# Interleaving the next turn's cached attention with this turn's dense products in a fused transformer kernel

## The chip, the core and the metric

The kernel runs on one core of one Trainium2 chip. The time is the device time of one execution in microseconds; the number compared is the median of several runs. A profile is one execution recorded by the hardware profiler. In it PE is TensorE, PEld its weight loads, DVE VectorE, ACT ScalarE, POOL GpSimd and SP SyncE.

## What is computed

Input rows x are 32 sequences of 64 positions, each of 512 values, in f32. The reference, cut to its four parts:

```python
x = x + attn(cond(x, ..., k_blocks, v_blocks, block_tables, kv_lens), ...)
x = x + ffn(cond2(x, id, W, b), ...)
# cond: q, k, v from x (8 query heads, 4 key groups, 64 wide), RMS norm, rotary; new keys and
#   values are scattered into a paged cache; each query attends to the 256 positions up to its own
scores = jnp.where((kpos <= pos) & (kpos > pos - WINDOW), scores, -jnp.inf)
# attn: ordinary causal attention, 16 heads of 32, over the 64 positions, with biases, on cond's output
# cond2: out = x @ W[id] + b[id], one of 16 expert matrices for each sequence
# ffn: the 8 best rows of each sequence, by a router score, go through attention (16 heads of
#   128, 8 key heads) and a gated feed-forward; the other rows pass unchanged
```

## The kernel before, in words

**Prologue.** Sequences are taken in 16 tiles of two (128 rows). For each tile TensorE projects queries, keys and values (`project`, L552), VectorE and ScalarE normalize and rotate, and SyncE stores new keys and values to `kv_new` and turned queries to `q_turned` in HBM. The output matrix of the cached attention is then multiplied into the three input matrices of self-attention (`fold`, L590: three matrices in four parts each, a part being eight 128x512 products; L594), so that self-attention reads the cached attention's output directly.

**Turns.** The main part has 8 turns (`TURNS`) of 4 sequences (two tiles, j = 0 and 1). A turn does, in this order:

- `attend`: cached attention in 16 steps s, each one sequence and one key group. TensorE makes scores (`scores`, L631, L638, for two steps at once), VectorE adds the mask and finds the maximum (`mask_scores`, L1333), ScalarE takes the exponential with its sum (`exp_scores`, L1033), VectorE inverts the sum and multiplies (`divide_probs`, L1340, L1343), TensorE transposes (`turn_probs`, L645), ScalarE copies out of PSUM (`copy_probs`, L1039), TensorE weighs the values for two steps (`weigh_values`, L657), ScalarE copies the output into `o_t` (`copy_outputs`, L1045).
- `self_attention`: key columns (L683), query columns (L692), scores (L714), values (L723), transposes of the probabilities (L730), weighted values (L738). VectorE masks (L1366), takes the maximum (L1375) and adds biases (L1356, L1361, L1380); GpSimd subtracts the maximum (L1614); ScalarE takes the exponential (L1072); VectorE copies (L1387), sums (L1390) and normalizes (L1395).
- `project_outputs`: transposes (L749) and the output matrix (L755) for j = 0 and 1; between them the next turn's keys are transposed (`turn_keys`, L617, L627; copied by ScalarE at L1026).
- `experts`: the residual sum (VectorE, L1401) is transposed (L765, copied at L1084) and multiplied with the expert's matrix (L778); VectorE adds its bias (L1408) and makes the router score (L1412). The first four steps of the next turn are begun here (`LEAD = 4`).

Every engine has its own queue, written out by hand, and waits on counting semaphores; `Signal.at(turn, n)` is the count after the n-th event of a turn. An engine that waits holds back all behind it in its queue.

**GpSimd** (`turn`, L1603) makes masks 2 and 3, then gathers the next turn's rows by indirect DMA (`gather`, L1554, issued at L1555): for each half j three small index copies (`set_indices`, L1566, after the values of the half's present rows have been weighed), four gathers from the cache (`gather_cached`, L1575), and five gathers of rows that this call has just made (`gather_fresh`, L1580), which overwrite some of the cached ones and so wait until those have landed (L1582). TensorE's `turn_keys` waits for both kinds (L619, L620). Then GpSimd subtracts maxima, adds the output bias (L1617), makes the next turn's first two masks, and adds the output rows (L1622) after `hid` of each half.

**SyncE** (L508 to L512) loads the rows of x, the four expert matrices of 1 MB (L497) with their biases, then the next turn's turned queries (L483), and stores the results (L503, L505) when they are made.

**Epilogue.** After turn 7 the rows are picked and go through the routed block; its weights come through a ring of six slots in the arena, five of which SyncE fills during turn 7 (L518).

In a turn PSUM banks 0, 1, 6 and 7 take the scores, 2 and 3 the transposed probabilities, 4 and 5 the outputs of the cached attention; the dense products use all eight.

## Time and profile before

| what | value |
|---|---|
| median of 3 runs | 1039.94 us (1039.51 to 1041.86) |
| the profiled execution | 1041.03 us |
| its span, first to last instruction | 1039.2 us |
| mean granted clock of TensorE | 0.965 of full |
| PE, PEld busy | 929.1, 578.0 us |
| DVE, ACT, POOL busy | 566.6, 354.9, 333.0 us |
| instructions | 17542 |
| moved by DMA | 134.00 MB, 145 GB/s at the HBM over the span |

The profiled execution is a run of its own: its time is 1.8 us over its span, and 1.1 over the median. Busy times are sums over the span; work of different engines lies side by side. An f32 product is two records of TensorE, a transpose one. Starts of consecutive records of one kind give the pitch, which is less than the time of one record because products are pipelined; a row of the timeline that says x32 covers 32 such records from its start.

### The profile page before, as it was taken

The page shows a single profiled execution, that of the slowest core. Times are in us where ns is not written, and L with a number is a line of the kernel's source. Part 1 is how long each engine was busy: PE and PEld are TensorE (multiplying, and loading weights), DVE is VectorE, ACT ScalarE, POOL GpSimd, SP SyncE. Part 2 cuts the span into 40 slices and gives each one's busy share as a digit, 9 for nine tenths or more (in the row PEclk, how much of TensorE's full clock was granted, in tenths as well). Part 3 has the DMA queues.
Part 4 walks back from the last instruction along what each step waited for, and adds up shares of the span by engine and source line. Part 5 has one row for each costly group of instructions (what it writes and reads, how often), then busy time and mean ns, then how long its engine had stood idle before and what let it go on. Part 6 is the DMA issues. An engine that isn't in the chain of part 4 may idle for free.

```text
span 1039.2 us, 17542 instructions
## 1 busy us (share of the span) xinstructions
PE 929.1 (89%) x5498; PEld 578.0 (56%) x5498; DVE 566.6 (55%) x1356; ACT 354.9 (34%) x1232; POOL 333.0 (32%) x341
## 2 busy tenths in 40 slices
PE   6689799899899899899899899899897599999996
PEld 2334344367476476476476475485483245756872
DVE  6698862246446445545645644644744374713960
ACT  2243341352352362352443433433521101731100
POOL 6300035138248257356265355364321100000000
PEclk9899899999999999999999999899999699999999
DMA  5653347212281370460560650640842634004420
GB/s 192 173 172 131 125 131 241 95 56 69 73 272 39 113 246 25 150 218 15 189 186 9 228 153 3 240 143 1 270 156 91 224 141 132 30 2 161 162 81 20
DMA packets 48500, 134.00 MB, mean 129 GB/s; under 512 B 16011, under 2 KB 16107, under 8 KB 41058
## 3 DMA queue, kind: packets, MB, share of 16 engines
q1 hardware_dynamic: 30848, 97.62, 27.2%
q0 software_dynamic: 12576, 23.64, 7.7%
q10 hardware_dynamic: 5042, 12.33, 3.7%
q8 instruction: 17, 0.28, 0.1%
q14 instruction: 17, 0.14, 0.0%
HBM read 128.75 MB, written 21.55 MB: 145 GB/s over the span
## 4 chain that ended last, share of the span: by engine, by line
PE 58%; issue 10%; POOL 8%; DVE 7%; ACT 6%; DMA 2%; POOLq 0%; DVEq 0%; ACTq 0%
PE bank L778 6%; PE bank L755 5%; PE bank L845 5%; PE bank L910 5%; PE bank L657 5%; POOL arena L1555 5%; PE bank L638 4%; PE bank L594 4%; PE bank L560 4%; PE bank L645 3%; PE bank L896 3%; PE bank L932 3%; POOL arena L1614 3%; ACT arena L1039 2%; PE bank L683 2%
## 5 line engine op out<-in xcount | busy, mean ns | idle before, releaser
L560 PE MATMUL bank<-arena 128*128 128x512 f32 x256 | 121.3, 628 | 27.9 <-DVE arena L1249 19.6
L560 PEld LDWEIGHTS bank<-arena 128*128 128x128 f32 x256 | 50.2, 202 | 89.5 <-issue 87.1
L1033 ACT ACTIVATE arena<-arena 128x320 f32<-128x320 f32 x128 | 72.6, 567 | 67.0 <-DVE arena L1333 66.2
L1333 DVE CUSTOM_DVE_ANT_0 arena<-bank,arena 128x320 f32<-128x320 f32 x128 | 62.5, 490 | 56.7 <-PE bank L638 54.5
L1555 POOL DMA_INDIRECT arena<-kv_new,arena x80 | 79.8, 998 | 32.6 <-issue 22.3
L645 PE MATMUL bank<-arena 128*128 128x128 f32 x384 | 62.5, 295 | 20.9 <-DVE arena L1343 14.1
L1039 ACT COPY arena<-bank 128x384 f32<-128x384 f32 x128 | 61.1, 483 | 44.2 <-PE bank L645 44.2
L1555 POOL DMA_INDIRECT arena<-in_cache,arena x64 | 66.0, 1031 | 31.2 <-issue 17.7
L657 PE MATMUL bank<-arena 128*64 128x128 f32 x768 | 61.0, 296 | 14.7 <-ACT arena L1039 14.6
L645 PEld LDWEIGHTS bank<-arena 128*128 128x128 f32 x384 | 42.8, 146 | 55.3 <-issue 31.6
L1356 DVE TENSOR_SCALAR arena<-bank,arena 32x256 f32<-32x256 f32 x64 | 30.9, 482 | 76.1 <-PE bank L683 75.3
L1650 POOL DMA_INDIRECT out<-arena x2 | 2.0, 1007 | 216.4 <-DVE arena L1546 216.4
L1622 POOL TENSOR_TENSOR arena<-arena 128x512 f32<-128x512 f32 x16 | 24.8, 1552 | 145.1 <-DVE arena L1408 145.1
L958 ACT ACTIVATE arena<-bank 128x64 f32<-128x64 f32 x192 | 39.6, 256 | 86.4 <-PE bank L560 74.9
L1593 POOL TENSOR_SCALAR arena<-arena 128x320 f32<-128x320 f32 x32 | 45.6, 1426 | 63.4 <-DVE arena L1333 60.3
L1343 DVE TENSOR_SCALAR arena<-arena 128x320 f32<-128x320 f32 x128 | 60.1, 470 | 4.6
L657 PEld LDWEIGHTS bank<-arena 128*64 128x64 f32 x768 | 44.6, 145 | 29.3 <-issue 25.4
L683 PE MATMUL bank<-arena 128*128 128x128 f32 x512 | 60.6, 277 | 0.0
L755 PE MATMUL bank<-arena 128*128 128x512 f32 x128 | 58.9, 601 | 1.4 <-ACT arena L1079 1.4
L683 PEld LDWEIGHTS bank<-arena 128*128 128x128 f32 x512 | 58.4, 191 | 1.4 <-issue 1.4
L778 PE MATMUL bank<-arena 128*64 128x512 f32 x256 | 58.4, 598 | 0.0
L845 PE MATMUL bank<-arena 128*128 128x512 f32 x128 | 57.6, 605 | 0.0
(189 smaller groups left out, 1717.7 us busy)
## 6 DMA issues: line engine op xcount, KB each, us to landing
arena<-in_w_exp SPq DMA_DIRECT2D x32, 1024.0 KB, 8.7
xh_rows<-arena SPq DMA_DIRECT2D x16, 512.0 KB, 2.6
arena<-in_f_qkv SPq DMA_DIRECT2D x8, 1024.0 KB, 4.9
arena<-in_w_main ACTq DMA_DIRECT2D x10, 512.0 KB
arena<-in_x_t ACTq DMA_DIRECT2D x16, 256.0 KB, 2.8
kv_new<-arena SPq DMA_DIRECT2D x16, 256.0 KB, 2.2
q_turned<-arena SPq DMA_DIRECT2D x16, 256.0 KB, 2.4
arena<-q_turned SPq DMA_DIRECT2D x16, 256.0 KB, 6.7
```

Of the source, the lines that this page charges most:

```text
L560: mm = pe.matmul(bank[2 * u + part][:], x_in[:, u, k, :], w_qkv[:, k, 512 * part:512 * part + 512], start=(k == 0), stop=(k == KD - 1))
L645: mm = pe.transpose(bank[2 + s % 2][:, c * P:(c + 1) * P], pc[:, s % 8, c * P:(c + 1) * P], ident)
L657: mm = pe.matmul(bank[4 + m % 2][64 * g2:64 * g2 + 64, 0:P], kv[:, j, tile, CG * CHD + g * CHD:CG * CHD + (g + 1) * CHD], pc_t[:, (2 * m + ...
L683: mm = pe.matmul(bank[6 + m // 2][:, (m % 2) * TT + j * P:(m % 2) * TT + (j + 1) * P], w_a_k[:, k, m * P:(m + 1) * P], o_t[:, k, j * P:(j ...
L755: mm = pe.matmul(bank[j][:], oa_t[:, j, k, :], w_a_o[:, k, :], start=(k == 0), stop=(k == KD - 1))
L778: mm = pe.matmul(bank[4 + j][64 * b:64 * b + 64, :], x_t[:, j, k, b * T:(b + 1) * T], w_exp[:, 2 * j + b, k, :], start=(k == 0), stop=(k = ...
L845: mm = pe.matmul(bank[4 + use % 4][:], fh_t[:, k, n * P:(n + 1) * P], ring[:, c % RING, k, :], start=(k == 0), stop=(k == KD - 1))
L1033: nc.scalar.activation(cols, cols, ACT.Exp, bias=neg_c[:, s % 4:s % 4 + 1], scale=-1.0, accum_out=sum_c[:, s % 4:s % 4 + 1]).then_inc(expe ...
L1039: nc.scalar.copy(pc_t[:, s % 4], bank[2 + s % 2][:, 0:3 * P]).then_inc(p_cop.sem, 1)
L1333: nc.vector.tensor_tensor_reduce(out=pc[:, s % 8, b * T:b * T + SPAN], in0=bank[SCORE_BANKS[s % 4]][:, 0:SPAN], in1=mk[:, b], scale=-1.0 / ...
L1343: nc.vector.tensor_scalar(cols, cols, rec_c[:, s % 4:s % 4 + 1], None, ALU.mult).then_inc(weighed.sem, 1)
L1555: return pool.indirect_dma_start(out=dst, out_offset=None, in_=table, in_offset=bass.IndirectOffsetOnAxis(ap=idx, axis=0), bounds_check=to ...
```

## The change

Two turns d and d+1 are now in work at once. The cached attention of turn d+1 is cut into eight pairs m of two steps (`attend(t, m)`), and each pair is put between two dense products of turn d: pairs 2 to 7 of turn d+1 follow its key columns, query columns, self-attention's scores, values, transposes and weighted values, and pairs 0 and 1 of turn d+2 stand around the first expert. A pair on TensorE is the scores of pair m, the weighted values of pair m-2 and the transposes of pair m-1. Keys of half j=1 of turn d+1 are transposed after turn d's query columns, keys of half j=0 of turn d+2 within turn d's output projection. Turn 0's pairs stand between the parts of the folds; turn 7 has no pairs of another turn beside it. The loops hold two turns each, as `o_t` and `oa_t` are doubled; `k_t` and `pa_t` no longer share space, `pa_t` takes the place of `w_c_t`. Cached attention now has banks 4 to 7, the dense products 0 to 3. GpSimd's gathers are split by halves: j=1 of turn d+1 at the start of turn d, j=0 of turn d+2 after the maxima and the output bias. SyncE loads turned queries half by half. The subtraction of the maximum stays on GpSimd, a half at a time. Functions that are only moved or renamed are left out.

```diff
+        pa_t = ar.take(PT, HP, P)
+        ar.next = at
...
+        k_t = ar.take(PT, 2, 2 * SPAN)
+        o_t, oa_t = [], []
+        for _ in range(2):
+            at = ar.next
+            o_t.append(ar.take(KD, TT))
+            ar.next = at
+            oa_t.append(ar.take(PT, KD, P))
         at = ar.next
-        k_t = ar.take(PT, 2, 2 * SPAN)
+        oa = ar.take(PT, D)
         ar.next = at
...
-        LEAD = 4
-        SCORE_BANKS = (0, 1, 6, 7)
+        PAIRS_T = STEPS // 2
...
+            def turn(d, ahead):
+                if ahead >= 1:
+                    load_queries(d + 1, 1)
+                load_turn(d)
+                if ahead >= 2:
+                    load_queries(d + 2, 0)
+            with sp.Fori(0, (TURNS - 2) // 2) as i:
+                for u in range(2):
+                    turn(i * 2 + u, 2)
+                    store_turn(i * 2 + u)
+            turn(TURNS - 2, 1)
+            store_turn(TURNS - 2)
+            turn(TURNS - 1, 0)
...
+            def attend(t, m, more=True):
+                if more:
+                    scores(t, m)
+                if m >= 2:
+                    weigh_values(t, m - 2)
+                else:
+                    weigh_values(t - 1, m - 2 + PAIRS_T)
+                if m >= 1:
+                    turn_probs(t, m - 1)
+                elif m == 0:
+                    turn_probs(t - 1, PAIRS_T - 1)
...
+            def turn(d, u, ahead):
+                key_columns(d, u)
+                if ahead >= 1:
+                    attend(d + 1, 2)
+                query_columns(d, u)
+                pe.wait_ge(ka_act.sem, ka_act.at(d, 1))
+                pe.wait_ge(ka_dve.sem, ka_dve.at(d, 1))
+                if ahead >= 1:
+                    turn_keys(d + 1, 1, (0, 1), (0, 1))
+                    attend(d + 1, 3)
+                    turn_keys(d + 1, 1, (0, 1), (2,))
+                pe.wait_ge(qa_act.sem, qa_act.at(d, 1))
+                pe.wait_ge(qa_dve.sem, qa_dve.at(d, 1))
+                self_scores(d, 0)
+                if ahead >= 1:
+                    pe.wait_ge(keys_cop.sem, keys_cop.at(d + 1, 3 * PT))
+                self_scores(d, 1)
+                if ahead >= 1:
+                    attend(d + 1, 4)
+                pe.wait_ge(sa_mask.sem, sa_mask.at(d, 2))
+                values(d, u, 0)
+                values(d, u, 1)
+                if ahead >= 1:
+                    attend(d + 1, 5)
+                pe.wait_ge(sa_mask.sem, sa_mask.at(d, 4))
+                turn_self_probs(d, 0)
+                pe.wait_ge(va_cop.sem, va_cop.at(d, 2))
+                turn_self_probs(d, 1)
+                if ahead >= 1:
+                    attend(d + 1, 6)
+                weigh_self_values(d, 0)
+                weigh_self_values(d, 1)
+                if ahead >= 1:
+                    attend(d + 1, 7)
+                turn_outputs(d, 0)
+                turn_outputs(d, 1)
+                project_outputs(d, u, 0)
+                if ahead >= 2:
+                    pe.wait_ge(oa_cop.sem, oa_cop.at(d, 2))
+                    turn_keys(d + 2, 0, (2, 3), (0, 1))
+                project_outputs(d, u, 1)
+                if ahead >= 2:
+                    turn_keys(d + 2, 0, (2, 3), (2,))
+                if ahead >= 1:
+                    attend(d + 2, 0, ahead >= 2)
+                if ahead >= 2:
+                    pe.wait_ge(keys_cop.sem, keys_cop.at(d + 2, 3))
+                turn_rows_of_x(d, 0)
+                turn_rows_of_x(d, 1)
+                expert(d, 0)
+                if ahead >= 2:
+                    attend(d + 2, 1)
+                elif ahead == 1:
+                    weigh_values(d + 1, PAIRS_T - 1)
+                expert(d, 1)
             turn_queries(PAIRS - 2, 0)
             pe.wait_ge(s_weights, 16 * (WPARTS + 6))
             pe.wait_ge(s_idx, 4)
...
             fold(0, (6, 7, 0, 1), (2, 3))
+            fold(1, (2, 3, 0, 1), (0, 1))
             pe.wait_ge(q_copied.sem, q_copied.at(PAIRS, 0))
-            fold(1, (2, 3, 5, 4), (0, 1, 2, 3))
+            pe.wait_ge(s_zero, 3)
+            turn_keys(0, 0, (4, 5), (0, 1, 2))
+            turn_keys(0, 1, (5, 4), (0, 1, 2))
+            pe.wait_ge(folded_act, 1)
+            scores(0, 0)
             pe.wait_ge(folded_dve, 1)
+            fold(1, (2, 3, 0, 1), (2,))
+            pe.wait_ge(keys_cop.sem, keys_cop.at(0, 3 * PT))
+            scores(0, 1)
+            turn_probs(0, 0)
...
+            attend(0, 6)
+            attend(0, 7)
             pe.wait_ge(folded_act, 3)
             pe.wait_ge(folded_dve, 3)
+            turn_keys(1, 0, (2, 3), (0, 1))
+            turn_keys(1, 0, (2, 3), (2,))
+            attend(1, 0)
+            pe.wait_ge(keys_cop.sem, keys_cop.at(1, 3))
+            attend(1, 1)
+            with pe.Fori(0, (TURNS - 2) // 2) as i:
+                for u in range(2):
+                    turn(i * 2 + u, u, 2)
+            turn(TURNS - 2, 0, 1)
+            turn(TURNS - 1, 1, 0)
...
+            def attend(t, u, m, more=True):
+                if more:
+                    exp_scores(t, 2 * m)
+                    exp_scores(t, 2 * m + 1)
+                if m >= 2:
+                    copy_probs(t, 2 * m - 2)
+                    copy_outputs(t, u, m - 2)
+                    copy_probs(t, 2 * m - 1)
+                elif m == 1:
+                    copy_probs(t, 0)
+                    copy_outputs(t - 1, 1 - u, PAIRS_T - 1)
+                    copy_probs(t, 1)
+                else:
+                    copy_probs(t - 1, STEPS - 2)
+                    copy_outputs(t - 1, 1 - u, PAIRS_T - 2)
+                    copy_probs(t - 1, STEPS - 1)
...
+            def attend(t, m):
+                for s in (2 * m, 2 * m + 1):
+                    mask_scores(t, s)
+                for s in (2 * m, 2 * m + 1):
+                    divide_probs(t, s)
...
+            def turn(d, ahead):
+                dve.wait_ge(ka_done.sem, ka_done.at(d, 2))
                 for m in range(2):
                     for h in range(4):
                         r = slice(32 * h, 32 * h + 32)
+                        ins = nc.vector.tensor_scalar(ka_blk[r, 2 + m, :, h, :], bank[1][r, m * TT:(m + 1) * TT].rearrange("p (b t) -> p b t", b=BT),
                                                       bk[r, 2 + m:3 + m], None, ALU.add)
                 ins.then_inc(ka_dve.sem, 1)
+                if ahead >= 1:
+                    attend(d + 1, 2)
+                dve.wait_ge(qa_done.sem, qa_done.at(d, 2))
                 for m in range(2):
+                    ins = nc.vector.tensor_scalar(qa_t[:, 2 + m, :], bank[3][:, m * TT:(m + 1) * TT], bq[:, 2 + m:3 + m], None, ALU.add)
                 ins.then_inc(qa_dve.sem, 1)
+                if ahead >= 1:
+                    attend(d + 1, 3)
+                self_softmax(d, 0)
+                if ahead >= 1:
+                    attend(d + 1, 4)
+                self_softmax(d, 1)
                 for j in range(PT):
+                    add_value_bias(d, j)
+                if ahead >= 1:
+                    attend(d + 1, 5)
                 for j in range(PT):
+                    dve.wait_ge(pa_tr.sem, pa_tr.at(d, j + 1))
+                    nc.vector.tensor_copy(pa_t[:, j, 4:8].rearrange("p h n -> p (h n)"), bank[1 + 2 * j][:]).then_inc(pa_dve.sem, 1)
                 for j in range(PT):
+                    nc.vector.tensor_reduce(sum_a[:, j], pa[:, j].rearrange("p h b t -> p (h b) t"), AX.X, ALU.add).then_inc(sa_sum.sem, 1)
+                    dve.wait_ge(sa_sum.sem, sa_sum.at(d, j + 1))
+                    nc.vector.reciprocal(rec_a[:, j], sum_a[:, j]).then_inc(sa_rec.sem, 1)
+                if ahead >= 1:
+                    attend(d + 1, 6)
                 for j in range(PT):
+                    dve.wait_ge(sa_rec.sem, sa_rec.at(d, j + 1))
+                    dve.wait_ge(pva.sem, pva.at(d, j + 1))
+                    nc.vector.tensor_tensor(oa[:, j].rearrange("p (n d) -> p n d", d=AHD), bank[j][:].rearrange("p (n d) -> p n d", d=AHD),
                                             rec_a[:, j].unsqueeze(2).to_broadcast([P, AH, AHD]), ALU.mult).then_inc(oa_norm.sem, 1)
+                if ahead >= 1:
+                    attend(d + 1, 7)
                 for j in range(PT):
+                    dve.wait_ge(z_done.sem, z_done.at(d, j + 1))
+                    dve.wait_ge(x_bias.sem, x_bias.at(d, j + 1))
+                    dve.wait_ge(xh_stored[j], d * 16 + 16)
                     nc.vector.tensor_tensor(xh[:, j, 0:D], bank[j][:], xr[:, j], ALU.add).then_inc(resid.sem, 1)
+                if ahead >= 2:
+                    attend(d + 2, 0)
+                add_expert_bias(d, 0)
+                if ahead >= 2:
+                    attend(d + 2, 1)
+                route(d, 0)
+                add_expert_bias(d, 1)
+                route(d, 1)
+                dve.wait_ge(rscore.sem, rscore.at(d, PT))
+                nc.vector.tensor_copy(score[:, bass.ds(d * PT, PT)], score_t).then_inc(sc_cop.sem, 1)
...
                 make_mask(i, 0)
                 make_mask(i, 1)
-            def turn(i, more):
-                make_mask(i, 2)
-                make_mask(i, 3)
-                if more:
-                    gather_cached(i + 1, 0)
-                    gather_cached(i + 1, 1)
-                    gather_fresh(i + 1, 0)
-                    gather_fresh(i + 1, 1)
+            def add_output_bias(d):
                 for j in range(PT):
-                    pool.wait_ge(sa_max.sem, sa_max.at(i, j + 1))
-                    scores = pa[:, j].rearrange("p h b t -> p (h b) t")
-                    nc.gpsimd.tensor_tensor(scores, scores, top_a[:, j].unsqueeze(2).to_broadcast([P, 2 * HP, T]), ALU.subtract).then_inc(sa_sub.sem, 1)
+                    pool.wait_ge(x_loaded[j], d * 16 + 16)
+                    nc.gpsimd.tensor_tensor(xr[:, j], xr[:, j], bo, ALU.add).then_inc(x_bias.sem, 1)
+            def add_outputs(d):
                 for j in range(PT):
-                    pool.wait_ge(x_loaded[j], i * 16 + 16)
-                    nc.gpsimd.tensor_tensor(xr[:, j], xr[:, j], bo, ALU.add).then_inc(x_bias.sem, 1)
-                if more:
-                    first_masks(i + 1)
+                    pool.wait_ge(hid.sem, hid.at(d, j + 1))
+                    nc.gpsimd.tensor_tensor(xr[:, j], xh[:, j, 0:D], xh[:, j, D:], ALU.add).then_inc(out_add.sem, 1)
+            def turn(d, ahead):
+                if ahead >= 1:
+                    gather_cached(d + 1, 1)
+                    make_mask(d + 1, 2)
+                    gather_fresh(d + 1, 1)
+                    make_mask(d + 1, 3)
                 for j in range(PT):
-                    pool.wait_ge(hid.sem, hid.at(i, j + 1))
-                    nc.gpsimd.tensor_tensor(xr[:, j], xh[:, j, 0:D], xh[:, j, D:], ALU.add).then_inc(out_add.sem, 1)
+                    pool.wait_ge(sa_max.sem, sa_max.at(d, j + 1))
+                    rows = pa[:, j].rearrange("p h b t -> p (h b) t")
+                    nc.gpsimd.tensor_tensor(rows, rows, top_a[:, j].unsqueeze(2).to_broadcast([P, 2 * HP, T]), ALU.subtract).then_inc(sa_sub.sem, 1)
+                add_output_bias(d)
+                if ahead >= 2:
+                    gather_cached(d + 2, 0)
+                    gather_fresh(d + 2, 0)
+                    first_masks(d + 2)
+                add_outputs(d)
             pool.wait_ge(s_idx, 4)
             gather_cached(0, 0)
```

## Rows read from the trace of the kernel before

**Rows 1.** The page, part 1: busy us, share, instructions.

```profile
PE 929.1 (89%) x5498; PEld 578.0 (56%) x5498; DVE 566.6 (55%) x1356; ACT 354.9 (34%) x1232; POOL 333.0 (32%) x341
```

**Rows 2.** TensorE's timeline, first key columns of turns 0, 1, 6, 7 (start, us).

```profile
227.88 1.95 PE L683 MATMUL bank<-arena 128*128 128x128 f32 x16
...
302.74 1.50 PE L683 MATMUL bank<-arena 128*128 128x128 f32 x12
...
680.08 1.95 PE L683 MATMUL bank<-arena 128*128 128x128 f32 x16
...
753.07 1.95 PE L683 MATMUL bank<-arena 128*128 128x128 f32 x16
```

**Rows 3.** TensorE's timeline: part of the folds, then stretches of turn 3.

```profile
163.44 20.80 PE L594 MATMUL bank<-arena 128*128 128x512 f32 x48
...
434.32 1.55 PE L657 MATMUL bank<-arena 128*64 128x128 f32 x12
...
441.95 0.81 PE L638 MATMUL bank<-arena 64*128 64x320 f32 x4
442.69 0.88 PE L645 MATMUL bank<-arena 128*128 128x128 f32 x6
443.89 0.88 PE L657 MATMUL bank<-arena 128*64 128x128 f32 x12 [0.32 <-ACT arena L1039]
444.70 0.81 PE L638 MATMUL bank<-arena 64*128 64x320 f32 x4
...
460.73 7.10 PE L692 MATMUL bank<-arena 128*128 128x256 f32 x32
467.75 3.67 PE L714 MATMUL bank<-arena 128*64 128x256 f32 x32
471.26 7.08 PE L723 MATMUL bank<-arena 128*64 128x256 f32 x64
```

**Rows 4.** GpSimd's timeline, last output rows and gathers between turns 2 and 3.

```profile
430.05 1.77 POOL L1622 TENSOR_TENSOR arena<-arena 128x512 f32<-128x512 f32 x1 [2.96 <-DVE arena L1408]
...
446.31 1.11 POOL L1555 DMA_INDIRECT arena<-in_cache,arena  x1 [0.91 <-POOL arena L1571]
...
456.84 1.02 POOL L1555 DMA_INDIRECT arena<-in_cache,arena  x1 [0.89 <-POOL arena L1571]
...
473.79 1.00 POOL L1555 DMA_INDIRECT arena<-kv_new,arena  x1 [0.30 <-issue]
```

**Rows 5.** DMA issues, median us to landing; windows 432:446, 446:451, 456:475, 174:186.

```profile
arena<-in_w_exp SPq DMA_DIRECT2D x4, 1024.0 KB, 8.2
...
arena<-in_cache,arena POOLq DMA_INDIRECT x4, 6.3
...
arena<-kv_new,arena POOLq DMA_INDIRECT x10, 2.7
arena<-in_cache,arena POOLq DMA_INDIRECT x4, 3.4
...
arena<-kv_new,arena POOLq DMA_INDIRECT x4, 7.4
```

**Rows 6.** SyncE's timeline, first and last expert matrix of a turn.

```profile
434.12 0.37 SPq L497 DMA_DIRECT2D arena<-in_w_exp  x1
...
440.69 0.35 SPq L497 DMA_DIRECT2D arena<-in_w_exp  x1
```

**Rows 7.** Groups by line, forms apart, whole span: busy us, mean ns.

```profile
L1033 ACT ACTIVATE arena<-arena 128x320 f32<-128x320 f32 x128 | 72.6, 567 | 67.0 <-DVE arena L1333 66.2
L1333 DVE CUSTOM_DVE_ANT_0 arena<-bank,arena 128x320 f32<-128x320 f32 x128 | 62.5, 490 | 56.7 <-PE bank L638 54.5 <-ACT arena L1033 1.3 <-issue 0.3
L1343 DVE TENSOR_SCALAR arena<-arena 128x320 f32<-128x320 f32 x128 | 60.1, 470 | 4.6
L1033 ACT ACTIVATION_READ_ACCUMULATOR arena<-arena 128x1 f32 x128 | 24.7, 193 | 0.0
L1366 DVE SCALAR_TENSOR_TENSOR arena<-bank,arena 128x512 f32<-128x512 f32 x32 | 22.1, 690 | 3.9 <-PE bank L714 2.7
L1340 DVE RECIPROCAL arena<-arena 128x1 f32<-128x1 f32 x128 | 20.2, 157 | 4.6 <-ACT arena L1033 4.5
L1390 DVE TENSOR_REDUCE arena<-arena 128x16 f32<-128x1024 f32 x16 | 19.5, 1216 | 0.2
```

610 lines of the change are left out of this document (282 added, 328 removed).

## The prediction, made before the changed kernel was run

> **What bounds the kernel now.** I read the busy totals first: TensorE is busy 929.1 of 1039.2 us [rows 1]. A busy TensorE is not one at its peak, so next I read what one turn costs. The first product of the key columns starts at 227.88 in turn 0, at 302.74 in turn 1, at 680.08 in turn 6 and at 753.07 in turn 7 [rows 2]. So turns 1 to 5 take 377.3 us, 75.5 each. TensorE's own timeline of one turn [rows 3] shows where those go. Dense stretches follow each other at a fixed pitch: 32 query columns in 7.0 us, self-attention's scores 3.5 (467.75 to 471.26), its values 7.0. The cached attention is different. A pair of steps comes every 2.74 us (two scores of adjacent pairs, 441.95 and 444.70), and in it the copy of the probabilities is waited for; one pair costs TensorE itself 0.74 for scores, 0.65 for six transposes at a pitch of 0.11 and 0.81 for values (443.89 to 444.70), with 0.15 for changing over 2.35. At the start of a turn there is more: before 434.32 TensorE mostly waits, and then 12 value products take 1.55 us where they take 0.88 later; the scores after them slow down as much. That is the lower level of the granted clock, 1.2 GHz.
>
> All of a turn's dense work by such pitches: 8 pairs at 2.35 (18.8), key and query columns 6.9 each, self-attention's scores 3.5, values 7.0, its 16 transposes 1.75, weighted values 2.0, output projection and experts 7.0 each (a fold part of eight 128x512 products is 3.47, 20.80 for six [rows 3]), 16 small transposes 1.75, keys 2.2: 65 us. So about 10.5 of the 75.5 could be won in a turn if nothing new waited.
>
> **What the change does, and its prices.** Each pair of turn d+1 now stands between two dense products of turn d, keys of half j=1 after the query columns, keys of half j=0 of turn d+2 in the projection. Counts of products, exponentials and copies stay the same. GpSimd subtracts the maximum in the kernel before already (L1614), so that half of the description is worth nothing. What moves is who waits for whom, and for that I walk one turn. T is the end of the second expert, R the start of the keys of j=1.
>
> *The gather of half j=1.* GpSimd's queue decides. It adds the output rows of turn d-1 first, as before ending 431.82 with T at 429.1 [rows 4]: T+2.7. Only then it sets indices and starts gathering: the first gather follows about 1.4 us later (0.91 of it idle behind the index copy [rows 4]), T+4.2. Gathers go at a pitch of 1.30 (456.84 to 473.79 is 13 of them), so the fourth cached one is issued at T+8.1. The fresh rows may be gathered only when the cached ones have landed, and one mask is made meanwhile. Landing takes 3.4 us when the queues are free, but 6.3 for those issued beside the expert weights [rows 5]; fresh rows take 2.7 free and 7.4 under the weights. In the new order these gathers fall on the weights: 4 x 1 MB, issued from 434.12, T+5, the last at 440.69 [rows 6], and 8.2 each to landing [rows 5]; the gathers issued between 446 and 451 were still late, so they hold the queues from T+6 to T+20 at least. I take 7.4 for the cached rows (they go beside the weights from start to end) and 5.3 for the last fresh gather, which sees their end: cached landed T+15.5, five fresh issued T+15.8 to T+21.0, landed about T+26. TensorE is there after key columns, a pair and query columns, 0.3 + 6.9 + 2.35 + 6.9 = T+16.4. It stands behind that wait with everything of turn d that follows, self-attention first. Wait: 9.6 us. Bounds: with free queues landed at T+11.6, fresh issued T+11.9 to T+17.1, landed T+20, wait 3.6 to 4.2; with 7.4 for each, 11.7. I take 9.6 because rows [rows 5] taken beside the weights are the nearest.
>
> *The clock.* Such a gap is longer than the one that lowered it before. I price one low stretch as there: 1.55 - 0.88 = 0.67, and as much again in the scores, 1.3 us [rows 3]. Bounds 0 (the old gap is gone) and 2.6 (two stretches).
>
> *The chain of a pair between dense products.* On VectorE a pair is two masks of 0.57 (with the accumulator's read), a wait for two exponentials of 0.57 + 0.19 each, and two divisions of 0.47 with some 0.16 for the reciprocal, 3.0 us in all [rows 7]. Beside key, query, expert and first self-attention products it is hidden: those are 3.5 to 7 us. In the second half it is not. After the second maximum (about R+15.4) VectorE has value biases 4 x 0.69 (priced by L1366, the same size of tile), pair 5 (3.0), two copies 1.4, two sums with reciprocals 2.9 (1.22 each and a small step), and only then the masks of pair 6, 1.15: R+26.6. TensorE has values, pair 5, 16 transposes, pair 6 and the weighted values behind it and would ask at R+25.1: wait 1.5. The transposed probabilities of pair 5 are copied on ScalarE behind two exponentials: 1.3. Then VectorE divides, normalizes outputs and masks pair 7 (R+30.7), ScalarE does two exponentials and three copies before it copies the outputs, R+33.4; TensorE would project at R+31.1: 2.3. The gather of j=0 is issued from R+21 after subtraction and bias; its last row lands at R+37.5 with TensorE there at R+36.9: 0.6. The copy of the expert's input now stands behind keys, two exponentials and three copies: 1.9. Sum 7.6, bounds 3 (the chain overlaps better than queues taken one by one say) and 11 (GpSimd and VectorE slow each other in that stretch).
>
> A full turn: 65 + 9.6 + 1.3 + 7.6 = 83.5 against 75.5.
>
> *The ends.* In the prologue eight pairs stand between parts of the folds. The key columns started at 227.88. Now: the second part of fold 1 ends at 177.3 (163.44 and four parts of 3.47 [rows 3]), the keys of j=1 wait for the last fresh row till about 181 (it lands 2.7 after an issue near 178), then ten slots of fold part and pair, six of them with a part of 3.47, end near 222; the gather of turn 1's half j=0 can start only when pair 3 has been weighed (near 211), and then needs five pitches, a landing beside the weights, six pitches, a landing: near 230. Keys, pair 0 and pair 1 of turn 1, with nothing dense between: key columns at 238, 10 later (bounds 3 and 14). Those two pairs are work that the turn then no longer has. Turn 0's gather of j=1 has no weights beside it and starts early, so no wait and no low clock: 83.5 - 10.9 = 72.6 against 74.9, -2.3. Turns 1 to 5: 5 x 8.0 = +40. Turn 6 has no keys of j=0 nor two of the scores, one transposition and 0.6 of wait, 3.8 in all: 79.7 against 73.0, +6.7. Turn 7 carries no pair of another turn and has the same chain as before, with query biases of VectorE waited for: +0.7. SyncE's queue: the query loads are split in three and moved ahead of the weights, one DMA of 256 KB earlier than them; the first turn's weights wait for eight scored steps, needed 60 us later: 0. The first of the ring chunks now waits for the weighted values: its product is tens of us later, 0.
>
> Sum: 10 - 2.3 + 40 + 6.7 + 0.7 = +55. The profiled execution took 1041.0 with a span of 1039.2, and its median is 1039.9, so span 1094 makes a run of 1096 by that one and **1095** by the median.
>
> **A rule of the skill against that.** The Trainium skill, "DMA: Bandwidth & Descriptors", section "Queues, rings and completion order", says that each DMA engine goes round the queues that have work, a packet at a time. By that the gathers would not wait for the weights but take turns with them, and only the free-queue landing times would count. The rows differ so far: 6.3 and 7.4 us beside the weights against 3.4 and 2.7.
>
> **Rivals.**
> 1. *The gathers get through as if alone.* For it: GpSimd's 1.30 pitch is slower than the queues need, and 3.4 us stands in the rows for the same gather. Against: the rows beside the weights. The wait is then 4.2, and five turns and turn 6 lose 5.4 each: 55 - 32 = +23, 1063.
> 2. *The wait is small and the chain hidden: faster.* One mechanism: the queues of VectorE and ScalarE overlap with the dense products, so the chain's waits fall from 7.6 to near 0 in seven turns (-53, +2 left), which is about even with the gathers late and decides below: with rival 1 beside it, +23 - 53 + some 0 to 6 back, 1010 to 1016. It tips the sign once the two waits of a turn, gather and chain with the clock, are together under some 10.5 (now 18.5). For it: key, query, value, projection and expert products are all longer than 3.0. Against: the stretch after the values counted above, where VectorE is full.
> 3. *The last gather is as late as 7.4 says twice, or VectorE falls behind beside GpSimd.* Turn 86 to 87: 1110 to 1115.
> 4. *The change doesn't do what it says.* If pairs could not run ahead because the next query or key tile were freed late, turns would keep 75.5 and the prologue's 10 be lost, near 1050. The second o_t and oa_t, and k_t apart from pa_t, speak against it.
>
> **Chances.** The forecast 0.60, rival 1 0.17, rival 2 0.13 (most of it below 1038, a little even), rival 3 0.07, rival 4 0.03. The range reaches from the near side of rival 4 to the near end of rival 3, 1042 to 1110. Faster by over 0.2% (2 us, about what a measurement of this kernel can tell from no change) 0.13, within it 0.03, slower 0.84.
>
> **What would show it.** TensorE idle 8 to 11 us before the keys of j=1 in each of turns 1 to 6, ended by the DMA of the fresh rows, and none in turn 0; cached gathers of that half landing after 6 us or more, those of j=0 after 3.4; a low clock once a turn behind it; key columns first at 238 and then every 83.5; waits of TensorE for VectorE's mask of pair 6 and for ScalarE's copy of outputs. A period under 75.5 makes the forecast wrong, and a gather wait under 4 us makes its largest step wrong.

## The result and the profile after

The changed kernel takes **1129.34 us** (median of 4 runs, 1126.53 to 1136.23) against 1040.9 for the kernel before, a ratio of 1.0854 with a 95% interval of 1.0797 to 1.0911. The profiled execution took 1130.33 us with a span of 1128.5. The forecast was 1095, the range ended at 1110: the sign and the main place of the loss were as forecast, the size was too small by 34 us.

About the same work is there. TensorE is busy 927.3 us against 929.1 [rows 1], in a span that is 89 us longer. It has 256 records fewer: the key columns go as 256 products of 256 columns now, where 512 of 128 stood, so the count of products did not stay the same, as the prediction had it; the busy time shows no cost of it.

```profile
PE 927.3 (82%) x5242; PEld 572.0 (51%) x5242; DVE 556.5 (49%) x1356; ACT 349.0 (31%) x1232; POOL 335.9 (30%) x341
```

The view of waits (engine and line that waited, what for; us in total, times, longest) names the loss at once. Line 621 is the transposition of the keys, of both halves and in the prologue too:

```profile
PE bank L621 <- DMA arena<-kv_new,arena: 105.2, 14, 13.9
...
PE bank L732 <- ACT arena L1151: 9.2, 7, 1.4
...
PE bank L747 <- ACT arena L1158: 8.0, 7, 1.4
PE bank L644 <- ACT arena L1089: 7.6, 8, 1.0
PE bank L633 <- DVE arena L1421: 3.4, 7, 0.5
```

The first key columns of turns 0 to 7 (TensorE's timeline, L676) start at 246.1, 322.0, 411.0, 497.7, 585.2, 675.9, 762.4 and 842.9, where turns 0, 1, 6 and 7 stood at 227.9, 302.7, 680.1 and 753.1 [rows 2]. TensorE in turn 3:

```profile
497.68 7.20 PE L676 MATMUL bank<-arena 128*128 128x256 f32 x32
504.81 0.81 PE L633 MATMUL bank<-arena 64*128 64x320 f32 x4
...
507.07 7.10 PE L685 MATMUL bank<-arena 128*128 128x256 f32 x32
525.75 1.96 PE L621 MATMUL bank<-arena 128*128 128x128 f32 x8 [11.58 <-DMA arena<-kv_new,arena]
527.64 1.44 PE L633 MATMUL bank<-arena 64*128 64x320 f32 x4
...
553.09 0.81 PE L633 MATMUL bank<-arena 64*128 64x320 f32 x4 [0.49 <-DVE arena L1421]
554.89 0.88 PE L644 MATMUL bank<-arena 128*64 128x128 f32 x12 [0.99 <-ACT arena L1089]
...
558.76 3.71 PE L732 MATMUL bank<-arena 128*128 128x512 f32 x8 [1.31 <-ACT arena L1151]
564.96 1.09 PE L621 MATMUL bank<-arena 128*128 128x128 f32 x8 [2.49 <-DMA arena<-kv_new,arena]
...
574.72 3.66 PE L747 MATMUL bank<-arena 128*64 128x512 f32 x16 [1.18 <-ACT arena L1158]
```

The pairs themselves do what was hoped: one costs 2.26 us between key and query columns (504.81 to 507.07), where a pair took 2.74 [rows 3]. But behind the query columns TensorE stands 11.58 us for fresh rows, and the eight transposes and four scores after it run slowly: 1.96 us where eight take 1.09 at 564.96, 1.44 where four take 0.81. The granted clock over 514.0 to 525.7 was 0.72, over 525.7 to 531.0 it was 0.64, so part of both stretches at 1.2 GHz, the lower of its two levels.

GpSimd's timeline of the same turn shows why the rows are late:

```profile
498.57 1.78 POOL L1731 TENSOR_TENSOR arena<-arena 128x512 f32<-128x512 f32 x1 [4.57 <-DVE arena L1470]
...
501.62 1.11 POOL L1675 DMA_INDIRECT arena<-in_cache,arena  x1 [0.90 <-POOL arena L1691]
...
505.65 0.99 POOL L1675 DMA_INDIRECT arena<-in_cache,arena  x1 [0.30 <-issue]
...
516.55 1.10 POOL L1675 DMA_INDIRECT arena<-kv_new,arena  x1 [7.53 <-DMA arena<-in_cache,arena]
...
521.88 1.00 POOL L1675 DMA_INDIRECT arena<-kv_new,arena  x1 [0.30 <-issue]
```

The output rows come first, the four cached gathers run from 501.62 to 505.65, and the first fresh one only at 516.55: 10.9 us after the last cached issue (10.3 to 12.4 in turns 1 to 6). SyncE asks for the first expert matrix at 502.90. In the DMA view of 504 to 516, q1 (the expert weights, their biases and the rows of x) moves 3.11 MB while q0 (the gathers) moves 0.87:

```profile
q1 hardware_dynamic: 653, 3.11, 78.6%
q0 software_dynamic: 293, 0.87, 20.1%
```

### The profile page after: what moved, and what is told of

It reads as the page before. It is cut to its first block, busy times and chain, and to the rows that moved or that the text cites. A ratio compares the mean times of both kernels' runs of the same rounds, so it can differ in the third digit from the quotient of the medians.

```text
span 1128.5 us, 16667 instructions
## 1 busy us (share of the span) xinstructions
PE 927.3 (82%) x5242; PEld 572.0 (51%) x5242; DVE 556.5 (49%) x1356; ACT 349.0 (31%) x1232; POOL 335.9 (30%) x341
## 4 chain that ended last, share of the span: by engine, by line
PE 40%; issue 20%; DMA 13%; POOL 10%; DVE 5%; ACT 3%; POOLq 1%; DVEq 0%; ACTq 0%
DMA arena<-in_cache,arena 8%; POOL arena L1675 5%; PE bank L966 5%; PE bank L901 5%; DMA arena<-kv_new,arena 5%; PE bank L572 4%; PE bank L732 3%; PE bank L747 3%; PE bank L952 2%; PE bank L988 2%; PE bank L621 2%; PE bank L633 2%; PE bank L606 2%; PE bank L676 1%; PE bank L704 1%
## 5 line engine op out<-in xcount | busy, mean ns | idle before, releaser
L1421 DVE CUSTOM_DVE_ANT_0 arena<-bank,arena 128x320 f32<-128x320 f32 x128 | 58.0, 490 | 150.7 <-PE bank L633 136.6
L621 PE MATMUL bank<-arena 128*128 128x128 f32 x160 | 30.9, 339 | 105.8 <-DMA arena<-kv_new,arena 105.2
L572 PEld LDWEIGHTS bank<-arena 128*128 128x128 f32 x256 | 50.3, 202 | 88.8 <-issue 88.2
L621 PEld LDWEIGHTS bank<-arena 128*128 128x128 f32 x160 | 23.7, 174 | 118.1 <-issue 116.9
L1076 ACT COPY arena<-bank 128x512 f32<-128x512 f32 (+1 forms) x48 | 24.1, 519 | 178.6 <-PE bank L621 178.5
L1014 ACT ACTIVATE arena<-bank 128x64 f32<-128x64 f32 x192 | 39.6, 256 | 84.8 <-PE bank L572 73.7
L633 PE MATMUL bank<-arena 64*128 64x320 f32 x256 | 56.9, 523 | 7.2 <-DVE arena L1421 3.4
L676 PE MATMUL bank<-arena 128*128 128x256 f32 x256 | 57.6, 382 | 2.9 <-issue 1.9
L966 PE MATMUL bank<-arena 128*128 128x256 f32 (+1 forms) x288 | 56.2, 356 | 1.4 <-ACT arena L1203 1.4
```

What stands on the lines that cost most here:

```text
L572: mm = pe.matmul(bank[2 * u + part][:], x_in[:, u, k, :], w_qkv[:, k, 512 * part:512 * part + 512], start=(k == 0), stop=(k == KD - 1))
L621: mm = pe.transpose(bank[banks[n % 2]][:, (m - cols[0]) * P:(m - cols[0] + 1) * P], kv[:, j, tile, g * P:(g + 1) * P], ident)
L633: pe.matmul(bank[6 + g2][:, 0:SPAN], q_blk[rows, j, 2 * b + g, :], k_t[rows, j, g, b * SPAN:(b + 1) * SPAN], start=True, stop=True).then_i ...
L676: mm = pe.matmul(bank[m // 2][:, (m % 2) * TT:(m % 2 + 1) * TT], w_a_k[:, k, m * P:(m + 1) * P], o_t[u][:, k, :], start=(k == 0), stop=(k ...
L966: mm = pe.matmul(bank[(3, 4, 5, 0)[f % 4]][:, w * S + cols.start:w * S + cols.stop], ring[:, (c + w) % RING, k, (f % 4) * P:(f % 4 + 1) * ...
```

## Experiments

Theory A: the interleaving lost its time because GpSimd's gathers are asked for early and land late, and late because they share the DMA queues with 4 MB of weights. Theory B: only GpSimd's place in its queue and the 1.30 us pitch set the landing. A third question is whether the pairs' own chain costs what the gather wait would hide. Line numbers in rows of the experiments are shifted by up to three against the changed kernel.

### 1. The weights wait for the gathers

```diff
                     sp.wait_ge(hid.sem, hid.at(i, j + 1 - PT))
+                    if j == 0 and ahead >= 1:
+                        sp.wait_ge(fresh[1], (i + 1) * 80 + 80)
                     for b in range(2):
```

> The expert weights of turn d are loaded only once the fresh rows of half j=1 of turn d+1 have landed; nothing else changes. Theory A (the gathers are late because the weights hold the DMA queues beside them): the landing of the cached rows falls from about 10 us to 3.5, TensorE's wait before the keys of j=1 falls from 11.6 us a turn to 4 to 5 in turns 1 to 6, the wait in the prologue from 13.9 to about 8; total about 1129 - 45 - 6 = 1078. Theory B (GpSimd's place in its own queue and its 1.30 us pitch set the landing, the weights don't matter): wait stays at 11 to 12, total 1129.

1078.94 us, ratio 1.0379 (1.0355 to 1.0403). Theory A's number. GpSimd's timeline and the view of waits:

```profile
480.54 1.00 POOL L1677 DMA_INDIRECT arena<-in_cache,arena  x1 [0.30 <-issue]
...
485.01 1.09 POOL L1677 DMA_INDIRECT arena<-kv_new,arena  x1 [1.09 <-DMA arena<-in_cache,arena]
...
490.34 1.00 POOL L1677 DMA_INDIRECT arena<-kv_new,arena  x1 [0.30 <-issue]
```

```profile
PE bank L623 <- DMA arena<-kv_new,arena: 48.2, 14, 8.3
```

From last cached issue to first fresh one it is 4.5 us now, not 10.9; the wait before the keys of j=1 is 3.5 to 4.5 us in turns 1 to 6, the longest (the prologue's) 8.3 instead of 13.9. What is left of the wait is theory B's part, GpSimd's place. The queues are not empty even so: over 477 to 484 q1, with turned queries and rows of x, moves 0.51 MB beside 0.95 of the gathers.

### 2. The cached gathers ahead of the output rows

```diff
                 if ahead >= 1:
-                    gather_cached(d + 1, 1)
                     make_mask(d + 1, 2)
...
                     first_masks(d + 2)
+                    gather_cached(d + 2, 1)
                 add_outputs(d)
```

(and the first one behind `first_masks(1)` ahead of the loop.)

> The four cached gathers of half j=1 stand before GpSimd's output additions of the turn before instead of behind them, so they are issued about 7 us earlier, before the weights. Theory A: cached rows land in 3.5 us, the fresh gathers start about T+7 instead of T+19 and land beside the weights at T+18 to T+20 against T+16.4 where TensorE asks: wait 2 to 4 us, total about 1129 - 50 = 1079, the wait in the prologue unchanged at 14. Theory B (only the place in GpSimd's queue counts): wait falls by the 7 us that the gathers start earlier, to about 4.5, total about 1085, and cached rows still take about 10 us to land.

1087.34 us, ratio 1.0467 (1.0418 to 1.0515), above both forecasts and nearer to theory B's 1085. By the total and by the wait (2.9 to 5.5 us in turns 1 to 6, mean 4.6, where A had 2 to 4 and B about 4.5) this would be B. What separates the two is the landing. The fresh gathers follow the mask at once (the rows below), 7.5 us into the turn whose key columns start at 483.1: the cached rows had landed within 6.3 us of their last issue and not after 10, which is theory A for the cached ones. The fresh ones then lie beside the weights (SyncE asks for the first at 491.09), and from 489 to 504 q0 moves 0.36 MB against 4.42 of q1. That they hold TensorE longer than I gave them is A's mechanism too, mis-sized.

```profile
484.31 1.19 POOL L1675 DMA_INDIRECT arena<-in_cache,arena  x1 [0.30 <-issue]
485.52 2.50 POOL L1731 TENSOR_TENSOR arena<-arena 128x512 f32<-128x512 f32 x2
...
490.56 1.10 POOL L1675 DMA_INDIRECT arena<-kv_new,arena  x1
```

### 3. Both, and the output bias behind the cached gathers of j=0

```diff
-                add_output_bias(d)
                 if ahead >= 2:
                     gather_cached(d + 2, 0)
+                add_output_bias(d)
+                if ahead >= 2:
                     gather_fresh(d + 2, 0)
                     first_masks(d + 2)
```

> Both edits, and GpSimd's output bias set between the cached and the fresh gathers of half j=0. If the gather waits are what the interleaving lost: wait before the keys of j=1 0 to 1 us, before those of j=0 0 to 1 (was 1.4 to 4.0), no low clock behind them, a full turn 70 to 72 us where the kernel before has 75.5, prologue wait about 8: total 1020 to 1035, faster than the kernel before. If instead the chain of the pairs has its own cost of more than 10 us a turn that the gather wait was covering, a turn stays at 75 or more and the total at 1050 or more.

1036.45 us, ratio 0.9960 (0.9937 to 0.9983): the whole loss is gone, though the total is 1.5 us above the range I gave. So the pairs' chain did not have the 10 us a turn of its own that the second expectation asked for. The view of waits:

```profile
PE bank L734 <- ACT arena L1153: 15.6, 7, 2.4
PE bank L623 <- DMA arena<-kv_new,arena: 13.2, 5, 8.3
```

No wait is left before the keys of j=1; 9.8 of the 13.2 lie in the prologue, the other 3.4 at the keys of j=0 in three turns. A turn takes 73.3 us (73.1 to 74.5), more than the 70 to 72 expected: the copied outputs are waited for 2.4 us, and the projection behind them takes 5.40 us where the second one takes 3.61, the clock over 437 to 445 being 0.79.

```profile
438.07 5.40 PE L734 MATMUL bank<-arena 128*128 128x512 f32 x8 [2.36 <-ACT arena L1153]
443.30 1.03 PE L623 MATMUL bank<-arena 128*128 128x128 f32 x8
444.17 3.61 PE L734 MATMUL bank<-arena 128*128 128x512 f32 x8
```

### 4. The first two edits without the bias

On the kernel of experiment 3, its third edit undone:

```diff
-                if ahead >= 2:
-                    gather_cached(d + 2, 0)
                 add_output_bias(d)
                 if ahead >= 2:
+                    gather_cached(d + 2, 0)
                     gather_fresh(d + 2, 0)
```

> The first two edits without the third: GpSimd's output bias stands ahead of the cached gathers of half j=0 again. If the bias only delays the gather of j=0: TensorE's wait before those keys comes back at 1.5 to 3.5 us in six turns, the wait for the copied outputs falls back from 2.4 to 1.3 in six turns; a turn 74 to 75 us, total about 1042. If the two cancel, total 1036 as with all three.

1043.74 us, ratio 1.0019 (1.0002 to 1.0036), slower than experiment 3, whose interval ends at 0.9983. Both signs are as the first expectation had them: the wait for rows of j=0 is back (1.5 to 4.1 us in six turns), that for the copied outputs falls to 1.3.

```profile
PE bank L623 <- DMA arena<-kv_new,arena: 25.6, 8, 8.3
...
PE bank L734 <- ACT arena L1153: 9.2, 7, 1.4
```

The traces show where the extra 1.1 us of experiment 3 came from. With the output bias behind the cached gathers, GpSimd works on it just when VectorE divides pair 6, and that division takes 1.50 us, once in each of six turns; in the changed kernel, where the bias stands ahead of the gathers, none takes over 0.63, and the same in this experiment. That is the "GpSimd and VectorE slow each other" of the prediction's upper bound for the chain, seen here at 1.1 us. Experiment 3:

```profile
430.60 2.49 POOL L1728 TENSOR_TENSOR arena<-arena 128x512 f32<-128x512 f32 x2
431.79 1.50 DVE L1433 TENSOR_SCALAR arena<-arena 128x320 f32<-128x320 f32 x1
433.40 0.39 DVE L1433 TENSOR_SCALAR arena<-arena 128x320 f32<-128x320 f32 x1
```

### 5. ScalarE's order

On the kernel of experiment 3:

```diff
                     attend(d + 1, 1 - u, 6)
-                    attend(d + 1, 1 - u, 7)
                 for j in range(PT):
                     act.wait_ge(oa_tr.sem, oa_tr.at(d, j + 1))
...
+                if ahead >= 1:
+                    attend(d + 1, 1 - u, 7)
```

and in the same way the copies of the expert's input ahead of pair 0.

> All three edits, and on ScalarE the two copies of transposed outputs ahead of pair 7, the two copies of the expert's input ahead of pair 0. If the chain waits named in the prediction are ScalarE's order: TensorE's wait before the output projection falls from 2.4 to about 1 us and that before the expert from 1.2 to 1.4 to under 0.5, and the low clock behind them goes; a turn from 73.3 to about 70.5, total about 1036 - 18 = 1018. If those copies are late because VectorE normalizes late (the wait is upstream), the waits stay and the total with them, 1034 to 1038.

1034.75 us, ratio 0.9940 (0.9920 to 0.9959). That is 1.7 us less than experiment 3 and not the 18 expected; the two intervals overlap, so no gain in the total is shown. The waits named are gone (under 0.5 us), so they were ScalarE's order. But TensorE now reaches the keys of j=0 sooner and waits there, 1.8 to 4.8 us in six turns, with a low clock behind it in turns 3 to 5 (0.95 to 0.98 over those turns, 1.00 over turns 1 and 2):

```profile
PE bank L623 <- DMA arena<-kv_new,arena: 27.6, 8, 7.9
```

One wait gave way to the next: the rows of j=0, whose gather starts once pair 3 is weighed and takes 17.4 to 20.3 us from there (four issues, a landing, five issues, a landing).

### 6. VectorE's sums behind pair 6

On the kernel of experiment 5:

```diff
+                if ahead >= 1:
+                    attend(d + 1, 6)
                 for j in range(PT):
                     nc.vector.tensor_reduce(sum_a[:, j], pa[:, j].rearrange("p h b t -> p (h b) t"), AX.X, ALU.add).then_inc(sa_sum.sem, 1)
...
-                if ahead >= 1:
-                    attend(d + 1, 6)
```

> As the run before, and on VectorE the two sums of self-attention behind pair 6 instead of ahead of it. If VectorE's place for the masks of pair 6 makes the two waits of 0.5 and 1.0 us before and in pair 6 and 7: both go, 1.5 us a turn, total about 1008. If VectorE is full there, the normalization is later by as much and the wait moves to the output projection: no change from the run before.

1044.04 us, ratio 1.0017 (0.9998 to 1.0036): 9 us slower than experiment 5, which neither expectation had. The two waits in pairs 6 and 7 are gone, so TensorE comes to the keys of j=0 1.3 us sooner in a turn. Their gather is issued at the same place, 36.0 us into the turn, and its rows land no sooner (0.5 us later in the mean), so the wait grows by 1.8 us a turn, about what was saved. The clock falls in every turn (0.95 or 0.96 over each):

```profile
PE bank L623 <- DMA arena<-kv_new,arena: 38.8, 8, 8.4
```

```profile
446.09 1.96 PE L623 MATMUL bank<-arena 128*128 128x128 f32 x8 [4.61 <-DMA arena<-kv_new,arena]
447.85 5.53 PE L734 MATMUL bank<-arena 128*128 128x512 f32 x8
```

The turns that had run at the full clock in experiment 5, 0 to 2, grow by 3.1 to 4.2 us. Turns 3 to 5, whose clock was low there already, change by 0.8 at most.

### 7. The prologue

On the kernel of experiment 6, pairs 3 and 4 without a fold part between them:

```diff
             attend(0, 3)
-            fold(2, (2, 3, 0, 1), (1,))
             attend(0, 4)
+            fold(2, (2, 3, 0, 1), (1,))
+            attend(0, 5)
             pe.wait_ge(folded_dve, 2)
             fold(2, (2, 3, 0, 1), (2,))
-            attend(0, 5)
-            fold(2, (2, 3, 0, 1), (3,))
             attend(0, 6)
+            fold(2, (2, 3, 0, 1), (3,))
```

with `copy_folded(2)` behind pair 6 on ScalarE and VectorE.

> As the run before, and in the prologue pairs 3 and 4 follow each other without a fold part between, so that pair 5, which frees the rows of half j=0 for turn 1's gather, comes one part of 3.47 us earlier, with the part behind it. If the gather of turn 1's half j=0 sets the end of the prologue: its wait falls from 8.3 to 5 to 6 and the total by 2 to 3.5 us. If not, no change.

1040.35 us, ratio 0.9990 (0.9973 to 1.0006), 3.7 us less than the run before, with intervals that still overlap. The traces show the gain in its place: the prologue's wait falls from 8.4 to 6.1 and the first key columns from 243.5 to 239.8.

### 8. The keys of j=0 behind both projections

On the kernel of experiment 5:

```diff
-                if ahead >= 2:
-                    pe.wait_ge(oa_cop.sem, oa_cop.at(d, 2))
-                    turn_keys(d + 2, 0, (2, 3), (0, 1))
                 project_outputs(d, u, 1)
                 if ahead >= 2:
+                    turn_keys(d + 2, 0, (2, 3), (0, 1))
                     turn_keys(d + 2, 0, (2, 3), (2,))
```

> The run with ScalarE's order (1034.75), and TensorE transposes the keys of half j=0 behind both output projections instead of between them, 3.45 us later. If the wait for that half's fresh rows (1.8 to 4.8 us in six turns, with a low clock behind the longer ones) is what is left of the loss: wait 0 to 1.3, no low clock, some 1.5 us given back for key copies that nothing covers now; a turn 69.5 to 71, total 1014 to 1022. If the rows come later by as much as they are asked for later, no change, 1033 to 1036.

1014.50 us, ratio 0.9742 (0.9717 to 0.9766). The wait is gone or under 0.4 us in five of six turns (1.9 us in turn 4), a turn is 69.0 to 69.8 but for that one with 73.7, and the projections run through, sixteen products in 7.15 us:

```profile
425.53 7.15 PE L734 MATMUL bank<-arena 128*128 128x512 f32 x16 [0.24 <-ACT arena L1150]
432.52 1.04 PE L623 MATMUL bank<-arena 128*128 128x128 f32 x8
```

### 9 and 10. All edits, and all but the sums

Experiment 9 is the kernel of experiment 8 with the edits of experiments 6 and 7 on it. Experiment 10 is the kernel of experiment 9 with the sums ahead of pair 6 again, as the changed kernel has them:

```diff
-                if ahead >= 1:
-                    attend(d + 1, 6)
                 for j in range(PT):
                     nc.vector.tensor_reduce(sum_a[:, j], pa[:, j].rearrange("p h b t -> p (h b) t"), AX.X, ALU.add).then_inc(sa_sum.sem, 1)
...
+                if ahead >= 1:
+                    attend(d + 1, 6)
```

> As the run before, with the sums behind pair 6 and the prologue's order. If the sums' order failed before only because the gather wait took its gain back and lowered the clock: now 1.5 us a turn less and 3 in the prologue, total 1002 to 1010. If moving the sums costs by itself, total no lower than the run before less 3.

1012.60 us, ratio 0.9736 (0.9705 to 0.9767): above the 1002 to 1010 of the first expectation, within the second.

> The run with all edits less one: the two sums of self-attention stand ahead of pair 6 again, the prologue's order stays. If the sums' order gives its 1.5 us a turn back as a later landing of the rows of half j=0 (the wait for them was 1.3 to 2.4 in five turns there): no difference, about 1011 to 1013, with 0.5 and 1.0 us waits in place of it. If the sums' order was a gain by itself: about 1018 to 1020.

1009.07 us, ratio 0.9700 (0.9672 to 0.9727), the fastest of the study and just below both expectations. So moving the sums is not seen to gain anything: with them behind pair 6 the wait for the rows of j=0 is 1.3 to 2.4 us in five turns and 0.3 in the sixth, without that edit it is 0.4 to 1.9 in three. Between these two the intervals of the ratios overlap, so I claim only that the sums' order doesn't pay. The fastest kernel's total:

```profile
PE 913.4 (91%) x5242; PEld 564.1 (56%) x5242; DVE 557.8 (55%) x1356; ACT 348.5 (35%) x1232; POOL 335.3 (33%) x341
```

## Why the prediction was wrong, step by step

The mechanism of the loss was right and its sizes were not. The step that failed is the price of a full turn, 83.5 us forecast and 88.1 measured. In it the landing of the cached rows of j=1 beside the weights was mis-sized first (7.4 us forecast, 10.9 measured), then the wait for the rows of j=0 (0.6 and 2.7) and the cost of the clock (1.3 and 2.9). In the prologue and in turn 0 the clock was put at nothing, and it cost there too. The sum against the trace, in us of span:

| term | forecast | measured |
|---|---|---|
| first key columns | 238 | 246.1 |
| turn 0 | 72.6 | 75.9 |
| turns 1 to 5 | 417.5 | 440.4 |
| turn 6 | 79.7 | 80.5 |
| from turn 7's key columns to the end | 286.8 | 285.6 |
| span | 1094 | 1128.5 |

- **The wait for the fresh rows of j=1: right in place and cause, too small.** It was there in turns 1 to 6 and not in turn 0, at the line named and behind the query columns. I gave 9.6; turns 1 to 5 have 10.8 to 12.7, mean 11.9, and turn 6 has 13.6. In turn 3 the first cached gather went out where I had it, 4.2 us after the second expert. I took 7.4 us for the landing from gathers issued 2 to 6 us after a load began; here they are issued from 1.3 before its first matrix to 2.8 behind it, and the next gather could start 10.9 us after the last of them. Whether that place makes the difference no run tells. The fresh rows gave some of it back: 3.9 us to the last landing where I had 5.3. Experiments 1 and 2 show both halves of the cause, and experiment 3 with both removed has no such wait at all. The bound "7.4 for each" comes to a wait of 12.0, not 11.7; that this is near the mean is luck, as neither landing was 7.4.
- **The gather of j=0: too small.** I gave 0.6; measured 1.4 to 4.0 in turns 1 to 5, mean 2.7, and 3.5 in turn 0. TensorE came where I had it, 36.7 to 37.2 us after R, the start of the keys of j=1, against 36.9, by two misses that cancel: 2.3 us less of waits on the way and 1.8 more of slow products. The rows came later, at R+38.4 to R+41.2 against R+37.5. The first issue was at R+22.2 to R+22.7 where I had R+21, and from there to the last landing it took 15.9 to 18.5 us where I had 16.5. Experiments 4, 5, 6 and 8 all turn on this term; it was the last to fall.
- **The clock: too small.** A turn of experiment 3, 73.3 us, less 5.8 of waits (2.4 for the copied outputs, 3.4 for the others of the chain below) and 1.8 for its slow projection leaves 65.7, so the 65 for dense work was nearly right. In the changed kernel a mean turn of 88.1 less 11.9, 2.7 and 4.9 of other waits leaves 68.6, and I put the 2.9 above 65.7 down to the clock, where I priced one stretch at 1.3; the largest bound, 2.6, was below it too. Not all of it is seen as clock. In turn 3 the three stretches behind the first wait are 1.8 longer than in experiment 3, and some 0.6 more is not placed. Turn 4 has a second slow stretch, a projection of 5.30 us behind the wait of 3.97, with a granted clock of 0.72 over 654 to 660.
- **Turn 0: a low clock where I had none.** Behind its wait of 3.5 us the eight transposes take 1.97 us and the projection 4.36, and the clock over 300 to 306 was 0.72. That, 0.6 of waits and the 0.7 of dense work make most of the 3.3 by which it is longer.
- **The chain of the pairs: mis-sized the other way.** Forecast 7.0 beside the j=0 term, measured 0.49 + 0.99 + 1.31 + 0.54 + 1.18 and some 0.4 at the turn's end, 4.9. The four places named (pair 6's masks on VectorE, pair 5's copied probabilities, the copied outputs and the expert's input on ScalarE) were all there, each smaller than its price; the 0.54, behind the copied keys, was not named. Experiment 5 shows that the last two of the four were an order and not a bound.
- **The prologue: one queue misread, and no price for the clock.** I said the first turn's weights wait for eight scored steps only. SyncE's turn 0 starts with the queries of turn 1's half j=1, which wait for all sixteen; SyncE's timeline has its first weights at 221.35, right on top of turn 1's fresh gathers (221.80 to 227.01). Those rows landed at 235.3 where I had 230, so the wait was 13.9 us and not 8. With the weights held back it is 8.3, and the key columns start 4.8 us earlier (experiment 1, 241.3). The other 3 of the 8 us lie behind the wait: from the landing to the key columns I had 8 us, and it took 10.9. The granted clock over 235.2 to 241.0 was 0.50, and the same stretch took 11.0 in experiment 1, behind its wait of 8.3.
- **Turn 6 came near its forecast by luck.** Its wait was 4.0 us longer than I gave it, and the rest of the turn 3.2 shorter.
- **Rival 1** (the gathers get through as if alone) fell as a forecast; its 4.2 us is the wait that experiment 1 measured, 3.5 to 4.5, though the total there was 1079 and not 1063. **Rival 2** was wrong here and right after repairs: with the waits out of the way a turn is 69 us, where the kernel before has 74.9 to 75.0 in turns 1 to 4 and 77.6 in turn 5. **Rival 3** had the turn nearest, 86 to 87, but not the way to it: neither landing was 7.4, and VectorE's part of the chain was smaller than forecast. **Rival 4** fell: the pairs ran ahead, at 2.26 us each.
- The subtraction on GpSimd was in the kernel before, as said; no run moves it, so its cost is not measured.

Sum of the misses: 8 in the prologue, 3 in turn 0, 23 in five turns, 1 in turn 6, -1 at the end: 34. Of the 23, 11.5 are the first wait, 10.5 the second, 8 what I put down to the clock and 3.5 dense work, less 10.5 for the chain.

## What to carry to other kernels

Work pulled ahead to fill an engine pulls its loads ahead too. Ask of each load what it now lies beside in the DMA queues and what its issuing engine does first; here the order on the issuing queues, SyncE's and GpSimd's, decided between 8.5% slower and even with the same interleaving (experiment 3), and ScalarE's order with a later place for one transposition on TensorE made it 2.6% faster (experiment 8; experiment 10, 3.0%). When one wait in an in-order chain is removed, the next late thing takes its place: experiment 5 showed no gain and experiment 6 lost, until experiment 8 moved the consumer of the late rows behind one more projection. No run has that move without ScalarE's order, so how the two share the gain is open. Order on the queues is cheap to change and worth trying before a schedule is given up.

## What the runs showed of the hardware

- Gathers issued by GpSimd as a 4 MB load starts land 10 us or more after the last of them, against 3.4 alone [rows 5]: 10.9 from last cached issue to first fresh one in the changed kernel, 4.5 with the load held back. The Trainium skill, "DMA: Bandwidth & Descriptors", section "Queues, rings and completion order", has the engines go round the queues that have work. The trace agrees that they share, 0.87 MB against 3.11 over 12 us, but a turn at the queue is not a half of it. And not everywhere: over 446 to 451 of the kernel before, with the four cached gathers issued from 446.31 to 450.33, the DMA view shows packets of q1 alone, 1.48 MB, where gathers issued from 456.84 on, with the queues free, land in 3.4. What settles the share no run here shows.

```profile
q1 hardware_dynamic: 380, 1.48, 101.3%
```

- A wait of 4.6 us was followed by a low clock (0.77 over 448 to 456 of experiment 6), and the projection behind it took 1.9 us more (5.53 against 3.60); one of 2.36 behind a changeover did the same (5.40, clock 0.79 over 437 to 445 of experiment 3), one of 1.31 did not (3.71). The Trainium skill, "TensorE: Matmul & The Clock Gate", section "HAM oscillation — how this bites in real kernels", describes this for a kernel that waits for DMA in each tile and starts each cold; the trace agrees, a gap of 11.58 us and 1.96 for 1.09 behind it, once in each of six turns.
- The length of the wait does not settle it. In turn 4 of experiments 8 and 10 TensorE waits 1.86 us for the same rows. In the first the granted clock over 574 to 582 is 0.56 to 0.58 and the turn takes 73.7 us, in the second it stays at 1.00 over the same stretch and the turn takes 71.1. The first scores behind that wait, in experiment 8 and in experiment 10:

```profile
575.88 1.44 PE L635 MATMUL bank<-arena 64*128 64x320 f32 x4 [0.54 <-ACT arena L1076]
...
575.04 0.81 PE L635 MATMUL bank<-arena 64*128 64x320 f32 x4 [0.54 <-ACT arena L1076]
```

- A VectorE division of 128x320 took 1.50 us instead of 0.39 while GpSimd worked on its output bias, 2.49 us for two tiles of 128x512 (experiment 3).
- Experiment 6 took away two waits, 6.8 and 3.4 us over all turns in the views of waits, and added 11.2 at the keys of j=0, about as much; yet its span grew by 10.3 (1033.0 to 1043.3). Over 400 to 545 the granted clock stood at 0.99 in experiment 5 and at 0.95 in experiment 6, so I read that loss as clock, by the slow projection above. That TensorE can lose time by arriving early at a wait was new to me.
